# A second ring and a GpSimd precompute for the residual of a binary residual block

## The chip, the cores and the metric

The kernel runs on one core of a Trainium2 chip. The metric is device time in microseconds of one execution, the median of several runs.

## The reference

The input is 32 images of 128 channels by 32 x 32 pixels, fp32. Each is group-normalised (32 groups of 4 channels), then goes through two binary 2 x 3 convolutions with batch norms, and the normalised input and the input itself are added back. Cut to what matters:

```python
def _pad(x): return jnp.pad(x, ((0, 0), (0, 0), (0, 1), (1, 1)))
def _L0_conv_ref(x, ...):
    out = _conv(bsign(_pad(x)), bsign(w1))
    out = jax.nn.relu(_bn(out, gamma1, beta1, mean1, var1))
    out = _conv(bsign(_pad(out)), bsign(w2))
    out = _bn(out, gamma2, beta2, mean2, var2) + x
    return jax.nn.relu(out)
return x + _L0_conv_ref(_gn(x), ...)
```

## The kernel before

Channels lie on the 128 partitions, one image is 1024 fp32 elements per partition, and all 32 images stay in SBUF (xs). Every engine has its own program, a loop over steps t that keeps several images in flight, and semaphores order them; the order within each engine is written out by hand.

For an image i the work goes: two bn_stats and an aggregate (VectorE), every four images a fold over groups (VectorE) and a chain of nine tiny scalar steps on GpSimd (L598 to L622: neg_mean, variance, the power that gives rstd, y_scale, mean_shift) and z_bias (L631); sign of x - mean into padded planes (ScalarE, L271); convolution 0 on TensorE into a pair of PSUM banks; threshold, the sign that stands for relu and sign of the first batch norm (ScalarE, L286); convolution 1; residual (VectorE, L414), relu (ScalarE, L313), and the addition of x, after which the image is stored from xs.

A row pair of the output shares work. Even and odd output rows lie in the two banks ("by parity"). For an ordinary image TensorE multiplies the odd input plane once by the sum of the two row weights (shared, 3 matmuls, L721), ScalarE copies that bank to the other (seed, L299), and TensorE adds 6 matmuls (own, L739) over the differences of even and odd planes that VectorE makes (differences, L388). A plain image needs neither seed nor differences in layer 0 but 12 matmuls (products, L700). Plain are images 0 to 4, 8, 12, 16, 20 and 24 (L171).

residual(i) reads the two banks, scales them by y_scale and adds x in two instructions of 512 elements, one for each parity, and writes u, a ring of four images. relu multiplies u by rstd and adds z_bias, in place. The addition of x is add_input on GpSimd: for even images four tensor_tensor adds of 256 elements, for odd ones an accumulating DMA from u (L640). For the last five images GpSimd does half and VectorE the other half (finish, L437). Before residual(i) writes u, VectorE waits until image i - 4 is added. GpSimd's adds of an even image wait until the differences of layer 1 of step t are made.

A VectorE step t runs, in this order: differences(1, t-1); in every fourth step three fold instructions; a bn_stats; two fold instructions; residual(t-3); the other bn_stats; differences(0, t+1) where that image isn't plain; an aggregate. GpSimd's iteration t runs a part of the scalar chain and add_input(t-5). ScalarE's iteration t runs threshold(t-1), seed(0, t), sign(t+1), seed(1, t-2), relu(t-4).

Of the kernel before, what the change touches and what calls it, by code (L numbers as in the profile page):

```python
# [21 lines left out]
def bass_preact_binary_conv(nc, x, w, prm, out):  # L22
# [22 lines left out]
    CHAINS = ((0, 1), (1, 2), (2, 4), (4, 6), (6, 8))  # L45

    LAST_CHAIN = (2, 4)
    PLAIN = 0
    SEEDS = (B - 7, B - 3)
    WARM = 4  # L50
    TAIL = 5
    LATE = B - 2
    SLOTS = (BATCH, 2)
    DIFFS = (2, BATCH)
    Y_MAX = float(TAPS * C)
    assert C == P and HALF == 512 and B % BATCH == 0

# [3 lines left out]
    with ExitStack() as ctx:  # L61
# [10 lines left out]

        planes = [sb(f"planes{l}", [P, SLOTS[l], EROWS + HR, WP], BF16) for l in range(L)]
        diffs = [sb(f"diffs{l}", [P, DIFFS[l], 2, HR, WP], BF16) for l in range(L)]
        u = sb("u", [P, BATCH, PIX], F32)
        warm = sb("warm", [P, HALF], BF16)
        ones = sb("ones", [P, 1], BF16)
        prm_sb = sb("prm_sb", [P, 4, L], F32)
# [19 lines left out]
        statT = sb("statT", [P, SQ], F32)  # L98
        gsum = sb("gsum", [P, SQ // GROUP], F32)
        gstat = sb("gstat", [P, SQ], F32)  # L100
        gtmp = sb("gtmp", [P, 4, BATCH], F32)
        mean_shift = sb("mean_shift", [P, BATCH], F32)
        neg_mean = sb("neg_mean", [P, B], F32)
        rstd = sb("rstd", [P, B], F32)
        y_scale = sb("y_scale", [P, B], F32)
        z_bias = sb("z_bias", [P, B], F32)


# [24 lines left out]
        shared_done = [sem(f"shared_done{l}") for l in range(L)]  # L133
        seeded = [sem(f"seeded{l}") for l in range(L)]
        conv_done = [sem(f"conv_done{l}") for l in range(L)]
        u_ready = sem("u_ready")
        v_ready = sem("v_ready")
        out_ready = sem("out_ready")
# [5 lines left out]

        CLEARS = 3
        FOLD = 5
        SCAL = 9
        ADDS = 4
        HALVES = 2

# [17 lines left out]

        def plain(l, i):

            return l == 0 and (i < BATCH or (i % BATCH == PLAIN and i < B - BATCH))  # L171

        def paired(l, i):

# [73 lines left out]
        @block.scalar  # L248
        def _(act):
            act.dma_start(prm_sb[:], prm).then_inc(prm_loaded, 16)  # L250
            act.wait_ge(w_loaded[0], 16)
            nc.scalar.activation(w_sign[:, 0], w_raw[:, 0], ACT.Sign).then_inc(w_signed, 1)
            act.wait_ge(cleared, CLEARS)

            def sign_w2():

                act.wait_ge(w_loaded[1], 16)
                act.wait_ge(sign_ready, 1)
                nc.scalar.activation(w_sign[:, 1], w_raw[:, 1], ACT.Sign, scale=th_sign[:]).then_inc(w_signed, 1)

            def sign(i):

                if not has(i):
                    return
                if i < len(LAST_CHAIN) * BATCH:
                    act.wait_ge(scal_step, chain_scals(chain_of(i)) + 1)
                else:
                    act.wait_ge(scal_step, scals(i // BATCH) + 1)
                if i >= SLOTS[0]:
                    act.wait_ge(conv_done[0], i - SLOTS[0] + 1)  # L270
                nc.scalar.activation(even_odd(planes[0][:, i % BATCH]), by_parity(image(i)), ACT.Sign,  # L271
                                     bias=neg_mean[:, i:i + 1]).then_inc(planes_ready[0], 1)

            def threshold(i):

                if not has(i):
                    return
                q = i % 2
                act.wait_ge(conv_done[0], i + 1)
                if i == 0:  # L280
                    act.wait_ge(threshold_ready, 1)
                    act.wait_ge(pads_ready, 2)
                if i >= 2:
                    act.wait_ge(shared_done[1], i - 1)
                    act.wait_ge(diffs_ready[1], i - 1)
                nc.scalar.activation(even_odd(planes[1][:, q]), acc[0][:, q].rearrange("p e (r c) -> p e r c", c=W),  # L286
                                     ACT.Sign, bias=th_bias[:]).then_inc(planes_ready[1], 1)

            def seed(l, i):

                if not has(i):
                    return
                if plain(l, i):
                    return
                if l == 1 and i in range(*SEEDS):
                    return
                sums = bank(l, i)
                act.wait_ge(shared_done[l], paired(l, i))
                nc.scalar.copy(sums[:, 1, :], sums[:, 0, :]).then_inc(seeded[l], 1)  # L299

            def relu(i):

                if not has(i):
                    return
                act.wait_ge(bias_ready, i // BATCH + 1)
                if i == B - 1:
                    for h in range(HALVES):
                        act.wait_ge(tail_u, h + 1)
                        nc.scalar.activation(u[:, i % BATCH, half(h)], u[:, i % BATCH, half(h)], ACT.Relu, bias=z_bias[:, i:i + 1],
                                             scale=rstd[:, i:i + 1]).then_inc(tail_v, 1)  # L310
                    return
                act.wait_ge(u_ready, i + 1)
                nc.scalar.activation(u[:, i % BATCH, :], u[:, i % BATCH, :], ACT.Relu, bias=z_bias[:, i:i + 1],  # L313
                                     scale=rstd[:, i:i + 1]).then_inc(v_ready, 1)

            for t in range(-1, END):
                threshold(t - 1)
                seed(0, t)
                sign(t + 1)
                if t == 0:  # L320
                    sign_w2()
                seed(1, t - 2)
                relu(t - 4)

        @block.vector
        def _(dve):
# [63 lines left out]
            def residual(i):  # L390
# [2 lines left out]
                    return  # L393
                sums = bank(1, i)
                dve.wait_ge(conv_done[1], i + 1)
                dve.wait_ge(scal_step, scals(i // BATCH) + SCAL)
                if i >= BATCH:

                    wait_added(dve, i - BATCH)
                    if i - BATCH >= B - TAIL:  # L400
                        dve.wait_ge(tail_out, i - BATCH - (B - TAIL) + 1)
                if i == B - 1:
                    for h in range(HALVES):
                        rows = slice(h * (HR // HALVES), (h + 1) * (HR // HALVES))
                        for e in range(2):
                            ins = nc.vector.scalar_tensor_tensor(  # L406
                                out=by_parity(u[:, i % BATCH, :])[:, e, rows], in0=sums[:, e, :].rearrange("p (r c) -> p r c", c=W)[:, rows],
                                scalar=y_scale[:, i:i + 1], in1=by_parity(image(i))[:, e, rows], op0=ALU.mult, op1=ALU.add)
                        ins.then_inc(tail_u, 1)
                        if h == 0:  # L410
                            finish(i - 1)
                    return
                for e in range(2):
                    ins = nc.vector.scalar_tensor_tensor(  # L414
                        out=by_parity(u[:, i % BATCH, :])[:, e], in0=sums[:, e, :].rearrange("p (r c) -> p r c", c=W),
                        scalar=y_scale[:, i:i + 1], in1=by_parity(image(i))[:, e], op0=ALU.mult, op1=ALU.add)
                ins.then_inc(u_ready, 1)

            def late_seed(i):

# [9 lines left out]
            def finish(i):  # L430

                for h in range(0 if i == B - 1 else 1, HALVES):
                    if i == B - 1:
                        dve.wait_ge(tail_v, h + 1)
                    else:
                        dve.wait_ge(v_ready, i + 1)
                    nc.vector.tensor_tensor(xs[:, i, half(h)], xs[:, i, half(h)], u[:, i % BATCH, half(h)], ALU.add).then_inc(tail_out, 1)  # L437

            def early_moments(i, h=None):
                for n in range(2) if h is None else (h,):  # L440
# [97 lines left out]
        def _(pool):  # L538
# [59 lines left out]
            def scalar(n, b, c0=0):  # L598

                cols = slice(b * BATCH, (b + 1) * BATCH)  # L600
                sq, msq, var_eps, std = (gtmp[:, m, :] for m in range(4))
                if n == 0:
                    pool.wait_ge(fold_step, folds(b) + FOLD)
                    ins = nc.gpsimd.tensor_tensor(neg_mean[:, b * BATCH + c0:(b + 1) * BATCH], gstat[:, c0:BATCH], neg_share[:, c0:BATCH], ALU.mult)  # L604
# [7 lines left out]
                    ins = nc.gpsimd.tensor_scalar(var_eps, var_eps, 0.0, GN_EPS, ALU.max, ALU.add)  # L612
                elif n == 5:
                    ins = nc.gpsimd.tensor_tensor(rstd[:, cols], var_eps, neg_half[:], ALU.pow)  # L614
                elif n == 6:
                    ins = nc.gpsimd.tensor_tensor(std, var_eps, rstd[:, cols], ALU.mult)  # L616
                elif n == 7:
                    ins = nc.gpsimd.tensor_tensor(y_scale[:, cols], std, half_scale[:].to_broadcast([P, BATCH]), ALU.mult)
                else:
                    ins = nc.gpsimd.tensor_tensor(mean_shift[:], neg_mean[:, cols], rstd[:, cols], ALU.mult)  # L620
                ins.then_inc(scal_step, 1)
# [7 lines left out]
            def bias(b):  # L629

                nc.gpsimd.tensor_tensor(z_bias[:, b * BATCH:(b + 1) * BATCH], mean_shift[:], z_shift[:].to_broadcast([P, BATCH]), ALU.add).then_inc(bias_ready, 1)  # L631

            def add_input(i, h0, h1):

                if not 0 <= i < B - 1:
                    return
                if by_dma(i):
                    if h0 == 0:
                        pool.wait_ge(v_ready, i + 1)
                        pool.dma_start(image(i), u[:, i % BATCH, :], accum_op=ALU.add).then_inc(x_added[i % BATCH], 16)  # L640
                    return
                if h0 == 0:
                    pool.wait_ge(v_ready, i + 1)
# [2 lines left out]
                        pool.wait_ge(fold_step, folds((i + 7) // BATCH) + 2)  # L646
                for h in range(h0, min(h1, ADDS // HALVES) if i >= B - TAIL else h1):
                    xi = image(i)[:, half(h, ADDS)]
                    nc.gpsimd.tensor_tensor(xi, xi, u[:, i % BATCH, half(h, ADDS)], ALU.add).then_inc(out_ready, 1)  # L649

            scalars(0, 0, SCAL, CHAINS[2][0])
            first_neg_mean(3)
# [5 lines left out]
            for t in range(END + 1):  # L658
# [12 lines left out]
                if 2 <= b < NB and t % BATCH == 2:  # L671
                    scalars(b, 0, 1)
                add_input(t - 5, 2, ADDS)

        @block.tensor
        def _(pe):
# [102 lines left out]
```

## Time and profile before

| | before |
|---|---|
| median of 3 runs | 158.41 us (158.38 to 158.76) |
| profiled execution | 158.7 us, span 156.9 us |
| TensorE matmul busy | 142.1 us, 91% |
| VectorE busy | 142.7 us, 91% |
| ScalarE busy | 133.4 us, 85% |
| GpSimd busy | 98.0 us, 62% |
| granted TensorE clock, mean | 0.989 |

The span goes from the first to the last instruction of the profiled execution; its time has 1.8 us more around it. Busy shares are means over stages. DVE is VectorE, ACT ScalarE, POOL GpSimd, PE TensorE's matmuls, PEld its weight loads, SP the engine that issues loads and stores. An instruction's duration overlaps the next one's start a little, so slots are read from start to start.

### The profile page before, as it was taken

The page shows a single profiled execution, that of the slowest core. Times are in us where ns is not written, and L with a number is a line of the kernel's source. Part 1 is how long each engine was busy: PE and PEld are TensorE (multiplying, and loading weights), DVE is VectorE, ACT ScalarE, POOL GpSimd, SP SyncE. Part 2 cuts the span into 40 slices and gives each one's busy share as a digit, 9 for nine tenths or more (in the row PEclk, how much of TensorE's full clock was granted, in tenths as well). Part 3 has the DMA queues.
Part 4 walks back from the last instruction along what each step waited for, and adds up shares of the span by engine and source line. Part 5 has one row for each costly group of instructions (what it writes and reads, how often), then busy time and mean ns, then how long its engine had stood idle before and what let it go on. Part 6 is the DMA issues. An engine that isn't in the chain of part 4 may idle for free.

```text
span 156.9 us, 2339 instructions
## 1 busy us (share of the span) xinstructions
PE 142.1 (91%) x625; PEld 60.2 (38%) x625; DVE 142.7 (91%) x288; ACT 133.4 (85%) x150; POOL 98.0 (62%) x193
## 2 busy tenths in 40 slices
PE   7977799999899979999999999999999999999900
PEld 2223344434344424444444444444444434444300
DVE  2689999999999969999999999999999899997992
ACT  3427866899979999799999999999999999997860
POOL 0654721756489527893489439872889288927890
PEclk9999999999999999999999999999999999999995
DMA  5999999999999999469637855668366934693877
GB/s 151 305 418 414 387 399 411 410 382 394 277 380 417 307 267 367 161 119 334 194 140 134 291 114 243 139 233 187 140 196 186 281 143 150 148 316 57 353 285 298
DMA packets 12396, 41.31 MB, mean 263 GB/s; under 512 B 1504, under 2 KB 1504, under 8 KB 12384
## 3 DMA queue, kind: packets, MB, share of 16 engines
q1 hardware_dynamic: 10368, 34.35, 56.2%
q0 software_dynamic: 1872, 6.82, 22.6%
q8 instruction: 5, 0.08, 0.2%
q14 instruction: 7, 0.06, 0.1%
q10 hardware_dynamic: 144, 0.00, 0.1%
HBM read 17.57 MB, written 16.78 MB: 219 GB/s over the span
## 4 chain that ended last, share of the span: by engine, by line
PE 55%; DVE 19%; DMA 10%; issue 5%; POOL 4%; ACT 3%; SPq 1%; DVEq 1%; POOLq 0%; ACTq 0%
PE acc L739 31%; PE acc L721 16%; PE acc L700 9%; DVE bn L343 6%; DMA xs<-u 6%; DVE u L414 5%; DMA xs<-x 4%; DVE xs L437 2%; DVE diffs L388 2%; POOL xs L649 2%; ACT planes L286 1%; DVE stat L352 1%; DVE u L406 1%; ACT u L313 1%; ACT planes L271 1%
## 5 line engine op out<-in xcount | busy, mean ns | idle before, releaser
L739 PE MATMUL acc<-diffs,w_sign 128*128 128x512 bf16 x324 | 80.0, 383 | 0.8 <-DVE diffs L388 0.6
L649 POOL TENSOR_TENSOR xs<-xs,u 128x256 f32<-128x256 f32 x64 | 47.4, 773 | 22.3 <-DVE diffs L388 22.3
L739 PEld LDWEIGHTS acc<-diffs,w_sign 128*128 128x128 bf16 x324 | 30.8, 97 | 42.7 <-DVE diffs L388 4.0
L343 DVE BATCH_NORM_STATS2 bn<-xs 128x6 f32<-128x512 f32 x64 | 42.9, 679 | 3.4 <-DMA xs<-x 3.4
L721 PE MATMUL acc<-planes,w_sum 128*128 128x512 bf16 x162 | 44.5, 383 | 1.4 <-DVE u L414 1.4
L388 DVE TENSOR_TENSOR diffs<-planes 128x1088 bf16<-128x1088 bf16 x54 | 42.9, 794 | 2.4 <-ACT planes L286 2.0
L414 DVE SCALAR_TENSOR_TENSOR u<-acc,y_scale,xs 128x512 f32<-128x512 f32 x62 | 43.2, 738 | 1.6 <-DMA xs<-u 1.4
L271 ACT ACTIVATE planes<-xs,neg_mean 128x1024 bf16<-128x1024 f32 x32 | 36.9, 1154 | 3.8 <-POOL neg_mean L572 2.9
L313 ACT ACTIVATE u<-u,z_bias,rstd 128x1024 f32<-128x1024 f32 x31 | 38.5, 1242 | 0.9 <-DVE u L414 0.9
L286 ACT ACTIVATE planes<-acc,th_bias 128x1024 bf16<-128x1024 f32 x32 | 35.6, 1113 | 2.4 <-PE acc L700 1.5
L299 ACT COPY acc<-acc 128x512 f32<-128x512 f32 x50 | 29.4, 589 | 6.8 <-PE acc L721 6.8
L700 PE MATMUL acc<-planes,w_sign 128*128 128x512 bf16 x120 | 29.1, 383 | 3.4 <-ACT planes L271 3.4
L721 PEld LDWEIGHTS acc<-planes,w_sum 128*128 128x128 bf16 x162 | 15.7, 98 | 21.7 <-ACT planes L286 2.4
L700 PEld LDWEIGHTS acc<-planes,w_sign 128*128 128x128 bf16 x120 | 11.4, 97 | 18.5 <-ACT planes L271 3.1
L640 POOL DMA_DIRECT2D xs<-u x13 | 11.9, 916 | 1.8 <-POOL rstd L614 1.8
L604 POOL TENSOR_TENSOR neg_mean<-gstat,neg_share 128x4 f32<-128x4 f32 (+1 forms) x8 | 1.5, 192 | 16.7 <-DVE gstat L372 16.7
L614 POOL TENSOR_TENSOR rstd<-gtmp,neg_half 128x4 f32<-128x4 f32 x8 | 8.7, 1089 | 0.7
L683 PE MATMUL acc<-warm 128*128 128x512 bf16 x16 | 6.3, 578 | 1.2 <-DVE warm L327 1.2
L352 DVE BATCH_NORM_AGGREGATE stat<-bn 128x2 f32<-128x12 f32 x32 | 6.5, 204 | 0.3
L616 POOL TENSOR_TENSOR gtmp<-gtmp,rstd 128x4 f32<-128x4 f32 x8 | 6.2, 777 | 0.2
L437 DVE TENSOR_TENSOR xs<-xs,u 128x512 f32<-128x512 f32 x6 | 5.3, 890 | 1.0 <-ACT u L313 1.0
L612 POOL TENSOR_SCALAR gtmp<-gtmp 128x4 f32<-128x4 f32 x8 | 4.4, 554 | 0.7
(60 smaller groups left out, 44.3 us busy)
## 6 DMA issues: line engine op xcount, KB each, us to landing
xs<-x SPq DMA_DIRECT2D x31, 512.0 KB, 5.5
out<-xs SPq DMA_DIRECT2D x27, 512.0 KB, 3.1
xs<-u POOLq DMA_DIRECT2D x13, 512.0 KB, 5.7
out<-xs SPq DMA_DIRECT2D x10, 256.0 KB, 2.3
w_raw<-w SPq DMA_DIRECT2D x2, 384.0 KB, 6.3
xs<-x SPq DMA_DIRECT2D x2, 256.0 KB, 3.2
prm_sb<-prm ACTq DMA_DIRECT2D x1, 4.0 KB, 3.1
```

The lines of the kernel that those rows point to most:

```text
L271: nc.scalar.activation(even_odd(planes[0][:, i % BATCH]), by_parity(image(i)), ACT.Sign, bias=neg_mean[:, i:i + 1]).then_inc(planes_ready[ ...
L286: nc.scalar.activation(even_odd(planes[1][:, q]), acc[0][:, q].rearrange("p e (r c) -> p e r c", c=W), ACT.Sign, bias=th_bias[:]).then_inc ...
L299: nc.scalar.copy(sums[:, 1, :], sums[:, 0, :]).then_inc(seeded[l], 1)
L313: nc.scalar.activation(u[:, i % BATCH, :], u[:, i % BATCH, :], ACT.Relu, bias=z_bias[:, i:i + 1], scale=rstd[:, i:i + 1]).then_inc(v_ready, 1)
L343: ins = nc.vector.bn_stats(bn6[:, i % BATCH, h, :], image(i)[:, half(h)])
L388: nc.vector.tensor_tensor(diffs[l][:, q].rearrange("p e r c -> p e (r c)"), even, odd, ALU.subtract).then_inc(diffs_ready[l], 1)
L414: ins = nc.vector.scalar_tensor_tensor(out=by_parity(u[:, i % BATCH, :])[:, e], in0=sums[:, e, :].rearrange("p (r c) -> p r c", c=W), scal ...
L640: pool.dma_start(image(i), u[:, i % BATCH, :], accum_op=ALU.add).then_inc(x_added[i % BATCH], 16)
L649: nc.gpsimd.tensor_tensor(xi, xi, u[:, i % BATCH, half(h, ADDS)], ALU.add).then_inc(out_ready, 1)
L700: ins = nc.tensor.matmul(acc[0][:, i % 2, e, :], w_sign[:, 0, g * KW + k, :], row[:, :, k:k + W], start=(g + k == 0), stop=(g == 1 and k = ...
L721: ins = nc.tensor.matmul(sums[:, 0, :], w_sum[:, l, k, :], planes[l][:, i % SLOTS[l], EROWS:EROWS + HR, k:k + W], start=(k == 0), stop=(k ...
L739: ins = nc.tensor.matmul(sums[:, e, :], w_sign[:, l, e * KW + k, :], diffs[l][:, q, e, :, k:k + W], start=False, stop=(k == KW - 1), skip_ ...
```

## The change

GpSimd computes x * rstd + z_bias for a whole image, ordered by parity, into u (base, a tensor_scalar of 1024 elements). residual becomes one VectorE instruction of 1024 elements that adds the scaled PSUM banks to u in place. relu has no scale and bias any more; it reads u by parity and writes v, a second ring, in the order of pixels. Both rings hold three images. relu(i) waits until image i - 3 is added, in place of VectorE's wait; base(i) waits for relu(i - 3), for z_bias of its batch and for the differences of layer 1 of image i + 1. Two of the nine scalar steps go. Images 12 and 20 are no longer plain. The core of the diff:

```diff
-    PLAIN = 0
+    PLAIN = (0, 1, 2, 3, 4, 8, 16, 24)
+    RING = 3
-        u = sb("u", [P, BATCH, PIX], F32)
+        u = sb("u", [P, RING, PIX], F32)
+        v = sb("v", [P, RING, PIX], F32)
-        SCAL = 9
+        SCAL = 7
-            return l == 0 and (i < BATCH or (i % BATCH == PLAIN and i < B - BATCH))
+            return l == 0 and i in PLAIN
 # ScalarE, relu
-                act.wait_ge(bias_ready, i // BATCH + 1)
+                if i >= RING:
+                    wait_added(act, i - RING)
+                    if i - RING >= B - TAIL:
+                        act.wait_ge(tail_out, i - RING - (B - TAIL) + 1)
+                z = u[:, i % RING, :].rearrange("p (e r c) -> p e r c", e=2, c=W)
+                out_rows = by_parity(v[:, i % RING, :])
...
                 act.wait_ge(u_ready, i + 1)
-                nc.scalar.activation(u[:, i % BATCH, :], u[:, i % BATCH, :], ACT.Relu, bias=z_bias[:, i:i + 1],
-                                     scale=rstd[:, i:i + 1]).then_inc(v_ready, 1)
+                nc.scalar.activation(out_rows, z, ACT.Relu).then_inc(v_ready, 1)
 # VectorE, residual
                 dve.wait_ge(conv_done[1], i + 1)
-                dve.wait_ge(scal_step, scals(i // BATCH) + SCAL)
-                if i >= BATCH:
-
-                    wait_added(dve, i - BATCH)
-                    if i - BATCH >= B - TAIL:
-                        dve.wait_ge(tail_out, i - BATCH - (B - TAIL) + 1)
+                dve.wait_ge(base_ready, i + 1)
+                z = u[:, i % RING, :].rearrange("p (e s) -> p e s", e=2)
...
-                for e in range(2):
-                    ins = nc.vector.scalar_tensor_tensor(
-                        out=by_parity(u[:, i % BATCH, :])[:, e], in0=sums[:, e, :].rearrange("p (r c) -> p r c", c=W),
-                        scalar=y_scale[:, i:i + 1], in1=by_parity(image(i))[:, e], op0=ALU.mult, op1=ALU.add)
-                ins.then_inc(u_ready, 1)
+                nc.vector.scalar_tensor_tensor(out=z, in0=sums, scalar=half_scale[:], in1=z, op0=ALU.mult, op1=ALU.add).then_inc(u_ready, 1)
 # GpSimd
+            def base(i):
+
+                if not has(i):
+                    return
+                if i % BATCH == 0:
+                    pool.wait_ge(bias_ready, i // BATCH + 1)
+                if i >= RING:
+                    pool.wait_ge(v_ready, i - RING + 1)
+                pool.wait_ge(diffs_ready[1], min(i + 2, B))
+                nc.gpsimd.tensor_scalar(u[:, i % RING, :].rearrange("p (e r c) -> p e r c", e=2, c=W), by_parity(image(i)),
+                                        rstd[:, i:i + 1], z_bias[:, i:i + 1], ALU.mult, ALU.add).then_inc(base_ready, 1)
...
                 add_input(t - 5, 2, ADDS)
+                base(t - 2)
```

The last image is done in two halves, as before, with one residual instruction of 512 elements for each half in place of two of 256; the accumulating DMA and the adds read v in place of u.

## Rows read from the trace of the kernel before

**Rows 1.** The page's busy times: engine, us, share of the span, instructions.

```profile
PE 142.1 (91%) x625; PEld 60.2 (38%) x625; DVE 142.7 (91%) x288; ACT 133.4 (85%) x150; POOL 98.0 (62%) x193
```

**Rows 2.** The chain of waits in order of time: start us, us, what.

```profile
33.25 1.31 DVE u L414 x2
...
46.71 9.64 DMA xs<-u
...
59.16 1.50 PE acc L739 x6
...
140.24 1.32 PE acc L739 x6
...
149.78 0.79 DVE u L406 x2
```

**Rows 3.** A window of one batch: us, busy (instructions) by engine, clock, DMA.

```profile
core 0: us, PE busy (x) PEld busy (x) DVE busy (x) ACT busy (x) POOL busy (x), PEclk, DMA share, GB/s
92.50:109.20 16.70, 16.70 (x76) 7.22 (x75) 16.36 (x34) 16.45 (x20) 11.45 (x20) 1.00 0.65 190
```

**Rows 4.** Timeline from 79 to 96 us: start, us, engine, line, operation, idle before.

```profile
79.56 0.71 POOL L612 TENSOR_SCALAR gtmp<-gtmp 128x4 f32<-128x4 f32 x1
...
83.47 0.72 DVE L388 TENSOR_TENSOR diffs<-planes 128x1088 bf16<-128x1088 bf16 x1
...
83.85 1.16 ACT L271 ACTIVATE planes<-xs,neg_mean 128x1024 bf16<-128x1024 f32 x1
...
84.48 2.78 POOL L649 TENSOR_TENSOR xs<-xs,u 128x256 f32<-128x256 f32 x4
84.72 1.39 DVE L414 SCALAR_TENSOR_TENSOR u<-acc,y_scale,xs 128x512 f32<-128x512 f32 x2
...
86.63 1.22 DVE L388 TENSOR_TENSOR diffs<-planes 128x1088 bf16<-128x1088 bf16 x1
...
87.89 0.67 DVE L388 TENSOR_TENSOR diffs<-planes 128x1088 bf16<-128x1088 bf16 x1
88.07 1.16 ACT L271 ACTIVATE planes<-xs,neg_mean 128x1024 bf16<-128x1024 f32 x1
...
92.55 0.67 DVE L388 TENSOR_TENSOR diffs<-planes 128x1088 bf16<-128x1088 bf16 x1
...
93.39 2.79 POOL L649 TENSOR_TENSOR xs<-xs,u 128x256 f32<-128x256 f32 x4 [2.28 <-DVE diffs L388]
```

**Rows 5.** Groups by line and shape: operation, count | busy us, mean ns | idle before.

```profile
L313 ACT ACTIVATE u<-u,z_bias,rstd 128x1024 f32<-128x1024 f32 x31 | 38.5, 1242 | 0.9 <-DVE u L414 0.9
L271 ACT ACTIVATE planes<-xs,neg_mean 128x1024 bf16<-128x1024 f32 x32 | 36.9, 1154 | 3.8 <-POOL neg_mean L572 2.9 <-POOL neg_mean L604 0.8
...
L614 POOL TENSOR_TENSOR rstd<-gtmp,neg_half 128x4 f32<-128x4 f32 x8 | 8.7, 1089 | 0.7
...
L309 ACT ACTIVATE u<-u,z_bias,rstd 128x512 f32<-128x512 f32 x2 | 1.6, 814 | 1.1 <-DVE u L406 0.9
...
L604 POOL TENSOR_TENSOR neg_mean<-gstat,neg_share 128x4 f32<-128x4 f32 x6 | 1.1, 191 | 10.7 <-DVE gstat L372 10.7
...
L259 ACT ACTIVATE w_sign<-w_raw,th_sign 128x768 bf16<-128x768 f32 x1 | 0.9, 917 | 0.0
...
L252 ACT ACTIVATE w_sign<-w_raw 128x768 bf16<-128x768 f32 x1 | 0.8, 842 | 3.7 <-DMA w_raw<-w 3.7
...
L586 POOL TENSOR_SCALAR th<-bn_shift,th 128x1 f32<-128x1 f32 x1 | 0.3, 262 | 0.1
```

**Rows 6.** Timeline of the beginning, 29 to 57 us.

```profile
29.32 1.39 DVE L414 SCALAR_TENSOR_TENSOR u<-acc,y_scale,xs 128x512 f32<-128x512 f32 x2
...
30.60 0.20 POOL L631 TENSOR_TENSOR z_bias<-mean_shift,z_shift 128x4 f32<-128x4 f32 x1
...
56.47 1.41 DVE L414 SCALAR_TENSOR_TENSOR u<-acc,y_scale,xs 128x512 f32<-128x512 f32 x2 [1.35 <-DMA xs<-u]
```

**Rows 7.** Timeline of the end, 141 to 150 us.

```profile
141.65 2.78 POOL L649 TENSOR_TENSOR xs<-xs,u 128x256 f32<-128x256 f32 x4 [3.49 <-DVE diffs L388]
...
147.78 1.40 DVE L414 SCALAR_TENSOR_TENSOR u<-acc,y_scale,xs 128x512 f32<-128x512 f32 x2
```

## What the change does to the time: the prediction

> **What bounds the kernel now.** I read the busy shares first [rows 1]. TensorE and VectorE are both busy for 91% of the span and ScalarE for 85%; GpSimd looks half free. A share of the whole span hides which engine ends last in a stage, so the chain of waits came next [rows 2]. From 59.2 us to 142 us it is one unbroken row of matmuls, of which the first and the last sixes stand there; before that it runs through VectorE and through the landing of one accumulating transfer, and after 142 us through VectorE again. The third view, a window over one batch of four images in the middle [rows 3], shows how thin the margins are: of 16.70 us TensorE works 16.70, ScalarE 16.45, VectorE 16.36 (durations that overlap a little) and GpSimd 11.45. So the middle is bound by TensorE, with two engines one or two per cent behind it, and only GpSimd has room. The timeline of that stretch then gives the slots from one start to the next [rows 4].
>
> I call differences(1, ·) at the head of a VectorE step D1 and differences(0, ·) near its end D0.
>
> **What the change gives VectorE.** residual is two 512-element instructions now, one of 1024 later. In the chain two of 512 elements take 1.31 us and two of 256 take 0.79 [rows 2]: 0.655 and 0.395 each, so 1.02 ns an element and 0.135 us fixed, and 1024 elements come to 1.18 us: 0.13 saved per image. An ordinary step now runs from D1 at 83.47 to D1 at 87.89 us with 0.50 of stall in it (its D0 took 1.22, D1 0.72), thus 3.92 unstalled and 3.79 after; the step with the folds is 87.89 to 92.55, 4.66, thus 4.53 [rows 4]. Without stalls a batch with no plain image needs 3 x 3.79 + 4.53 = 15.9 us.
>
> **TensorE and ScalarE.** A six takes 1.32 us [rows 2], 0.22 a matmul: 16.5 us for a batch with a plain image (75), 15.84 without (72). Images 12 and 20 thus free 0.66 us of TensorE each, and cost VectorE one more D0 and ScalarE one more copy. ScalarE's two signs 83.85 and 88.07 [rows 4] show 4.22 us per image that isn't plain. The relu loses its scale operand; the two weight signs of equal size, 0.917 with one and 0.842 without [rows 5], price that at 0.075 us. So ScalarE needs 4 x 4.145 = 16.6 us in such a batch. Relieving TensorE is worth 0.1 us there, as ScalarE comes right behind; the new input order, strided on the way out and not in, I cost at nothing, as the sign L271, which reads strided rows of the same number, is not slower than L313 [rows 5].
>
> **What GpSimd gets.** Per image one tensor_scalar over 1024 elements with two per-channel operands; per batch two 4-element steps go. No such row exists. The fixed part is 0.26 us, from the 1-element tensor_scalar L586 with a per-channel operand [rows 5]. Per element the nearest rows are the adds: four of 256 elements in 2.79 us where nothing disturbs them [rows 4], 0.70 each; with 0.19 for a 4-element one [rows 5], 2.0 ns an element for two inputs. Upper end: 0.26 + 2.05 = 2.3 us. With one input stream half of that, 1.3 us. Lower end: ScalarE's slope on fp32 from SBUF, (1.242 - 0.814) / 512 = 0.84 ns [rows 5], 1.1 us. I take 1.2, nearer to one stream than to two, since the second stream is what the instruction lacks. The Trainium skill (GPSIMD Engine Reference, 3. Performance versus the Vector engine) calls a body of at most two operations bound by its port at 1.03 cycles an element, an estimate of 0.88 us plus the fixed part; by it the sum below would be about a microsecond lower, and no run here shows it yet.
>
> **Where that lies.** Not beside VectorE, although GpSimd is free: the two exclude each other when D1 or D0 runs. D0 at 86.63 met the last add of the group that began at 84.48 and took 1.22 us; the tensor_scalar of 4 elements at 79.56 met D1 and took 0.71, where a 4-element step like L604 takes 0.19 [rows 4, 5]. Each waits for the instruction that the other has running, to its end. The residual at 84.72 beside four adds is undisturbed, and so are they. So what is free for GpSimd in a step is the time from D1's end to D0: D0 begins 3.16 us after D1 now (83.47 to 86.63), 3.03 after the change, and D1 takes 0.72: 2.3 us.
>
> In a step with an even image GpSimd runs four adds, from 0.84 to 3.63 us after D1's start [rows 4], and then the base. D0 is wanted at 3.03, waits 0.60, and is through at 4.2. The base, queued by then, goes next, to 5.4, and the next D1, wanted at 4.25, waits for it. A stalled difference gives back 0.13 of its slot, so the step is 5.2 us instead of 3.8. In the next step the last scalars (var_eps, the 1.09 us power of L614 [rows 5]), the transfer's issue and the base follow each other, and the base meets D0: 4.7 us. The third is like the first, 5.2. In the fourth the base stands behind the fold and runs clear of D0: 4.65. Sum 19.7 us against 16.7. In a batch with a plain image the first step has no D0, D1 slips in between the fourth add and the base, and GpSimd runs one instruction behind from there: 3.5 + 3.85 + 4.7 + 5.35 = 17.4 us. VectorE's own slack (16.6 - 15.9) is used up in this; TensorE and ScalarE then idle, and the unplain images cost more than they free.
>
> **Beginning.** base(1) stands on GpSimd behind the whole scalar chain of batch 1, which ends with z_bias at 30.60 + 0.20; two removed steps bring that to 30.25. With the base it is 31.5, where residual(1) began at 29.32 [rows 6]: VectorE, in order, waits 2.1 us, with D0 and bn_stats behind it; the shorter instructions give back 0.7. So +1.4. The ring of three moves the wait for image 3's transfer (9.64 us to land [rows 2], 1.35 of it waited for [rows 6]) from VectorE to relu(6) on ScalarE, about the same size: +0.2 with the batch around it. Later transfers have two steps to land, as now.
>
> **End.** add_input(27) and base(30) wait for the last D1, then two adds and a base go before residual(30), and two more and another base before residual(31). With GpSimd's group at 141.65 to 144.43 and base(29) behind it, D1 slips 0.45; base(30) ends near 149.4 where residual(30) began at 147.78 [rows 7], and base(31) near 152.0 where residual(31) stands at 149.78 in the chain [rows 2]. Shorter pieces return 0.35. So +2.0.
>
> **Sum**, against the profiled execution's 158.7 us (span 156.9 and 1.8 around it): +1.4 beginning, +0.2 for the batch of image 8, +3.0 and +3.0 for those of 12 and 20, +0.7 for that of 16, +0.4 and +0.8 for the two last, where the bn_stats run out and VectorE has more room, +2.0 end: +11.5, 170.2 us. The median of the runs is 0.3 lower, so 170.
>
> **Rivals.** (a) The base runs at the two-input rate, 2.3 us. Then GpSimd has its 11.45 us a batch [rows 3], less about one for the two steps that go, and 9.2 for the bases, 19.6 in all, and seven or eight differences in between cost it about half a microsecond each of their 0.72: 23 us a batch, some 4 above my sum for six batches, and 4 more at the two ends: 198 us. For it speaks that the adds' rate is the only one shown; against, the second stream. (b) Faster: the conflicts stay inside VectorE's slack. That is decided at one place, the even step: if adds and base together stay under about 2.8 us past D1 (a base under 0.3 us), or the base doesn't hold the next D1, TensorE stays the bound. Then the two batches give 0.1 each, the 1.35 us wait on VectorE goes, the end gets 0.5 shorter: 156.4 us. Against it: the tensor_scalar that was blocked by D1 [rows 4], and the 2.79 us that the adds alone take of 2.3. (c) Only half of the stalls appear, because VectorE and GpSimd drift into an order in which the base falls behind bn_stats and residual: about 165 us; this belongs to the forecast's own range, 163 to 178. (d) One instruction across two PSUM banks saves nothing: 0.13 for each of 32 images where VectorE is the bound, 173 us, also inside.
>
> **How the numbers follow.** Forecast with (c) and (d): 0.63. Rival (a), with rates between 1.5 and 2.3 us a base: 0.18. Rival (b) and what lies near no change: 0.19, of which faster 0.12, within 0.3% 0.06 and just slower 0.01. A difference of 0.3%, 0.5 us, is about what a measurement of this kernel can tell from none. Slower in all: 0.82. The range goes from 159, which leaves out most of (b), to 194, which leaves out the slowest quarter of (a).
>
> **What would show it.** Right: the base's row near 1.2 us; D0 and D1 well above 0.72 on the mean; GpSimd over 130 us busy; TensorE waiting for differences in the middle; the chain there running through VectorE and GpSimd; residual(1) waiting for the base. Wrong: differences that stall no more than now and an unbroken TensorE chain (b); a base above 2 us with VectorE waiting for it (a). The sum fails above all if the base's price or the order of waiting instructions at the shared access is other than I read it.

## The result, and the profile after

The changed kernel takes 177.81 us (median, 177.64 to 178.08) where the one before takes 158.4: a ratio of 1.122, 95% interval 1.117 to 1.126. The profiled execution's span is 176.1 us, 19.2 more than before. The forecast was 170, slower, with a range of 159 to 194. Medians and ranges are of all runs; ratios leave out the slow ones, those over 1.5% above the fastest of the same kernel.

The page of the changed kernel: busy times, then the chain's shares by engine and by line, then groups (as in [rows 1] and [rows 5]).

```profile
PE 143.0 (81%) x619; PEld 58.1 (33%) x619; DVE 151.6 (86%) x257; ACT 130.8 (74%) x152; POOL 144.1 (82%) x209
...
POOL 67%; DVE 13%; issue 11%; DMA 3%; PE 1%; ACT 1%; SPq 1%; POOLq 0%; DVEq 0%; ACTq 0%
...
L652 POOL TENSOR_TENSOR xs<-xs,v 128x256 f32<-128x256 f32 x64 | 50.5, 820 | 5.2 <-DVE diffs L394 4.7
...
L394 DVE TENSOR_TENSOR diffs<-planes 128x1088 bf16<-128x1088 bf16 x56 | 50.8, 914 | 0.5 <-ACT planes L288 0.4
L412 DVE SCALAR_TENSOR_TENSOR u<-acc,half_scale,u 128x1024 f32<-128x1024 f32 x31 | 39.4, 1271 | 12.8 <-POOL u L633 12.5
L633 POOL TENSOR_SCALAR u<-xs,rstd,z_bias 128x1024 f32<-128x1024 f32 x32 | 49.0, 1530 | 0.8
...
L320 ACT ACTIVATE v<-u 128x1024 f32<-128x1024 f32 x31 | 32.8, 1057 | 3.6 <-DVE u L412 3.2
```

GpSimd went from 98 to 144 us. TensorE, which carried the chain through the whole middle, has 1% of it left; GpSimd has 67%. "Busy 82%" does not look like a full engine at first sight; that GpSimd carries the time is seen in the chain, which walks through it instruction by instruction. A stretch of that chain, in order of time (start, us, what; [rows 2] before):

```profile
63.98 3.27 POOL xs L652 x4
67.25 1.66 POOL u L633
69.00 0.23 POOL gtmp L607
69.31 1.03 POOL rstd L609
70.34 0.28 issue
70.64 0.94 POOL xs L643
71.59 1.25 POOL u L633
```

It is GpSimd's program read aloud: adds, base, scalars, transfer, base. "issue" is time in which GpSimd waited for nothing that the profile shows, the gap between two of its instructions. The windows give three batches (columns as in [rows 3]): those of images 12, 16 and 28.

```profile
62.90:82.26 19.36, 16.86 (x72) 6.57 (x72) 18.68 (x30) 16.82 (x21) 17.97 (x23) 1.00 0.60 172
82.26:101.06 18.80, 17.03 (x75) 7.07 (x75) 17.55 (x30) 16.08 (x20) 17.41 (x23) 1.00 0.57 168
138.52:156.81 18.29, 14.98 (x66) 6.08 (x67) 14.10 (x17) 12.81 (x15) 17.00 (x21) 1.00 0.57 168
```

GpSimd is busy 17.0 to 18.0 us in each, and the rest is its gaps. The other engines vary (VectorE 18.7 to 14.1) and the length hardly follows. In the timeline of the first of the three the two engines can be seen to hold each other up (as in [rows 4]):

```profile
62.90 0.67 DVE L394 TENSOR_TENSOR diffs<-planes 128x1088 bf16<-128x1088 bf16 x1
...
66.71 1.13 DVE L394 TENSOR_TENSOR diffs<-planes 128x1088 bf16<-128x1088 bf16 x1
...
67.25 1.66 POOL L633 TENSOR_SCALAR u<-xs,rstd,z_bias 128x1024 f32<-128x1024 f32 x1
...
69.02 1.28 DVE L412 SCALAR_TENSOR_TENSOR u<-acc,half_scale,u 128x1024 f32<-128x1024 f32 x1 [0.57 <-POOL u L633]
...
71.57 1.85 DVE L394 TENSOR_TENSOR diffs<-planes 128x1088 bf16<-128x1088 bf16 x1
...
73.70 3.32 POOL L652 TENSOR_TENSOR xs<-xs,v 128x256 f32<-128x256 f32 x4
...
75.73 0.70 DVE L394 TENSOR_TENSOR diffs<-planes 128x1088 bf16<-128x1088 bf16 x1
...
76.48 1.13 DVE L394 TENSOR_TENSOR diffs<-planes 128x1088 bf16<-128x1088 bf16 x1
...
77.01 1.66 POOL L633 TENSOR_SCALAR u<-xs,rstd,z_bias 128x1024 f32<-128x1024 f32 x1
...
77.71 0.97 DVE L370 TENSOR_TENSOR stat<-stat,mean_sq 128x4 f32<-128x4 f32 x1
...
80.23 1.20 POOL L633 TENSOR_SCALAR u<-xs,rstd,z_bias 128x1024 f32<-128x1024 f32 x1
...
81.51 0.78 POOL L601 TENSOR_SCALAR gtmp<-gstat 128x4 f32<-128x4 f32 x1
81.52 0.71 DVE L394 TENSOR_TENSOR diffs<-planes 128x1088 bf16<-128x1088 bf16 x1
...
82.26 0.67 DVE L394 TENSOR_TENSOR diffs<-planes 128x1088 bf16<-128x1088 bf16 x1
```

The base at 80.23 is alone and takes 1.20 us. The one at 77.01 waited for D1 (76.48, itself held up by the last of the adds that began at 73.70) and took 1.66; behind it a 4-element addition of the fold took 0.97. The 32 bases took 49.0 us, 1.53 each, where 1.20 undisturbed would come to 38.4: 10.6 us more on the engine that carries the chain. The other way round the base holds up D1 less often than the schedule had it: of the twelve D1 from 62.90 to 114.64 it held two (71.57 and 109.73), six waited for a fourth add, and four ran clear.

Measured between the D1 that open the batches, the 19.2 us are: 3.1 up to step 7, 0.6 in the batch of image 8, 2.65 in that of 12, 2.1 in that of 16, 2.65 in that of 20, 2.0 in that of 24, 2.85 in that of 28, and 3.2 from there to the end.

### The profile page after: what moved, and what is told of

Same layout as the page of the kernel before. It is cut to its first block, busy times and chain, and to the rows that moved or that the text cites. A ratio compares the mean times of both kernels' runs of the same rounds, so it can differ in the third digit from the quotient of the medians.

```text
span 176.1 us, 2350 instructions
## 1 busy us (share of the span) xinstructions
PE 143.0 (81%) x619; PEld 58.1 (33%) x619; DVE 151.6 (86%) x257; ACT 130.8 (74%) x152; POOL 144.1 (82%) x209
## 4 chain that ended last, share of the span: by engine, by line
POOL 67%; DVE 13%; issue 11%; DMA 3%; PE 1%; ACT 1%; SPq 1%; POOLq 0%; DVEq 0%; ACTq 0%
POOL u L633 24%; POOL xs L652 22%; POOL xs L643 6%; DVE bn L349 5%; POOL rstd L609 4%; DMA xs<-x 3%; POOL gtmp L601 3%; POOL gtmp L603 2%; DVE diffs L394 2%; DVE xs L432 1%; POOL mean_shift L611 1%; POOL gtmp L607 1%; POOL neg_mean L599 1%; POOL z_bias L622 1%; PE acc L743 1%
## 5 line engine op out<-in xcount | busy, mean ns | idle before, releaser
L743 PE MATMUL acc<-diffs,w_sign 128*128 128x512 bf16 x336 | 83.1, 384 | 7.3 <-DVE diffs L394 4.2
L652 POOL TENSOR_TENSOR xs<-xs,v 128x256 f32<-128x256 f32 x64 | 50.5, 820 | 5.2 <-DVE diffs L394 4.7
L394 DVE TENSOR_TENSOR diffs<-planes 128x1088 bf16<-128x1088 bf16 x56 | 50.8, 914 | 0.5 <-ACT planes L288 0.4
L412 DVE SCALAR_TENSOR_TENSOR u<-acc,half_scale,u 128x1024 f32<-128x1024 f32 x31 | 39.4, 1271 | 12.8 <-POOL u L633 12.5
L633 POOL TENSOR_SCALAR u<-xs,rstd,z_bias 128x1024 f32<-128x1024 f32 x32 | 49.0, 1530 | 0.8
L320 ACT ACTIVATE v<-u 128x1024 f32<-128x1024 f32 x31 | 32.8, 1057 | 3.6 <-DVE u L412 3.2
L704 PE MATMUL acc<-planes,w_sign 128*128 128x512 bf16 x96 | 23.1, 383 | 4.1 <-ACT planes L273 4.1
L643 POOL DMA_DIRECT2D xs<-v x13 | 12.1, 932 | 1.8 <-POOL rstd L609 1.8
L370 DVE TENSOR_TENSOR stat<-stat,mean_sq 128x4 f32<-128x4 f32 (+2 forms) x11 | 6.6, 603 | 0.4
L432 DVE TENSOR_TENSOR xs<-xs,v 128x512 f32<-128x512 f32 x6 | 5.5, 937 | 0.9 <-ACT v L320 0.9
```

The costliest lines, as they stand in the source:

```text
L320: nc.scalar.activation(out_rows, z, ACT.Relu).then_inc(v_ready, 1)
L394: nc.vector.tensor_tensor(diffs[l][:, q].rearrange("p e r c -> p e (r c)"), even, odd, ALU.subtract).then_inc(diffs_ready[l], 1)
L412: nc.vector.scalar_tensor_tensor(out=z, in0=sums, scalar=half_scale[:], in1=z, op0=ALU.mult, op1=ALU.add).then_inc(u_ready, 1)
L633: nc.gpsimd.tensor_scalar(u[:, i % RING, :].rearrange("p (e r c) -> p e r c", e=2, c=W), by_parity(image(i)), rstd[:, i:i + 1], z_bias[:, ...
L652: nc.gpsimd.tensor_tensor(xi, xi, v[:, i % RING, half(h, ADDS)], ALU.add).then_inc(out_ready, 1)
L704: ins = nc.tensor.matmul(acc[0][:, i % 2, e, :], w_sign[:, 0, g * KW + k, :], row[:, :, k:k + W], start=(g + k == 0), stop=(g == 1 and k = ...
```

## The experiments

Two theories were open. G: GpSimd's own program is full, and its work together with the differences that hold it up sets the 19 us of a batch. V: VectorE's stalled differences set it, as the recorded schedule had it. Beneath both lies a question that the trace of before could only suggest: whether it is the shared access or simply the length of the base.

**The plain images alone.**

```diff
-    PLAIN = (0, 1, 2, 3, 4, 8, 16, 24)
+    PLAIN = (0, 1, 2, 3, 4, 8, 12, 16, 20, 24)
```

> The changed kernel with images 12 and 20 plain again, as before. Two theories of the 19 us a batch. G: GpSimd's own program is full, and its work with the differences that hold it up sets the batch; then a D0 less in two batches saves what it held up GpSimd, 0.56 us each (the batches of 12 and 20 took 19.36, those with a plain image 18.80): 177.8 - 1.1 = 176.7 us. V: VectorE's stalled differences set the batch, as in the recorded schedule (19.7 without, 17.4 with a plain image): 177.8 - 4.6 = 173.2 us.

177.01 us (176.59 to 177.55), 0.8 less than the changed kernel. The ratios' intervals overlap (1.117 [1.110, 1.123] and 1.122 [1.117, 1.126]), so the size is read from the traces: the batches of 12 and 20 took 18.9 us in place of 19.36, those of 8 and 16 18.8 as before. G's figure, not V's.

**The base in four pieces.**

```diff
-                nc.gpsimd.tensor_scalar(z, by_parity(image(i)), ...).then_inc(base_ready, 1)
+                for e in range(2):
+                    for r in range(0, HR, HR // 2):
+                        ins = nc.gpsimd.tensor_scalar(z[:, e, r:r + HR // 2], by_parity(image(i))[:, e, r:r + HR // 2], ...)
+                ins.then_inc(base_ready, 1)
```

> base in four instructions of 256 elements, so that a difference waits for a quarter at most. V (VectorE's stalls set the batch): D1 waits up to 0.4 us and not 1.2, about 1 us less in each of two or three places a batch, some 12 us in all: about 166 us. G (GpSimd's serial work sets it): three more fixed parts of about 0.2 us an image, 4 x 0.6 us a batch, and more differences get in between: 190 us or more.

205.98 us (two runs). A row of its timeline, and its group on VectorE:

```profile
74.57 2.16 POOL L636 TENSOR_SCALAR u<-xs,rstd,z_bias 128x256 f32<-128x256 f32 x4
...
L412 DVE SCALAR_TENSOR_TENSOR u<-acc,half_scale,u 128x1024 f32<-128x1024 f32 x31 | 39.8, 1283 | 43.7 <-POOL u L636 43.7
```

Four undisturbed quarters take 2.16 us, 0.96 more than one whole base. Over 32 images that is 31 us of GpSimd's time, and the kernel lost 28. V fell with this: D1 did get shorter (0.98 to 0.83 us on the mean), and the time rose. The quarters also price an element: (1.20 - 0.54) / 768 = 0.86 ns, with 0.32 us fixed.

**A quarter of the base.**

```diff
+                rows = HR if i < RING else HR // 4
-                nc.gpsimd.tensor_scalar(z, by_parity(image(i)), ...)
+                nc.gpsimd.tensor_scalar(z[:, :, 0:rows], by_parity(image(i))[:, :, 0:rows], ...)
```

> base covers a quarter of the rows from image 3 on, the rest of u is left as it was (that part of the computation is left out). It should take about 0.5 us where 1.2 was. G: 0.7 us less of GpSimd's serial work an image, 2.8 a batch and more for what is held up less: 16.4 or below, so TensorE is the bound again, 159 to 162 us. V: 0.7 us less only where a base meets a difference, two or three times a batch, about 11 us: 167 us.

163.40 us (two runs, 163.24 and 163.56): between the two figures and nearer to G's. The batches from that of image 8 to that of 20 came to 16.8 to 17.3 us; the chain lies on TensorE, VectorE and GpSimd by turns (28, 27 and 22%).

**A base that reads nothing.** In two lengths: a memset of 1024 elements, and one of 1324, which takes as long as the real base.

```diff
-                nc.gpsimd.tensor_scalar(u[...], by_parity(image(i)), rstd[:, i:i + 1], z_bias[:, i:i + 1], ALU.mult, ALU.add).then_inc(base_ready, 1)
+                nc.gpsimd.memset(u_long[:, i % RING, :], 0.5).then_inc(base_ready, 1)
```

> base is a memset of the same 1024 elements, which reads nothing, so the residual is not added (that part is left out). If what costs is the access that GpSimd's reads and the differences share, base should no longer be held up (mean 1.53 us falls to its unstalled time) and D1 should come back from 0.98 towards 0.75 us, and the time falls by the 0.33 us of 32 bases and the stalls with them: below 167 us. If the access plays no part and only the length of the instruction counts, a memset of about 1 us leaves some 174 us.

160.51 us (158.87 to 161.27): the shared access, not the length alone.

> As the base that only writes, but with 1324 elements, so that one takes about 1.2 us, as long as the undisturbed base of the changed kernel (1.195 us), and still reads nothing (the residual is left out). If the access shared with the differences is most of the loss, this stays near 164 us: 160.5 and 0.25 us more of GpSimd's work an image, half of it hidden. If the length of the work on GpSimd is most of it, it comes near 170 us or above.

163.26 us (162.76 to 163.85), 14.5 us less than the changed kernel, with the same order, the same waits and an instruction as long. Groups and timeline of the long memset:

```profile
L395 DVE TENSOR_TENSOR diffs<-planes 128x1088 bf16<-128x1088 bf16 x56 | 46.8, 842 | 0.7 <-ACT planes L289 0.7
...
L634 POOL MEMSET u<- 128x1324 f32 x32 | 40.6, 1270 | 0.4
```

```profile
63.34 1.20 POOL L634 MEMSET u<- 128x1324 f32 x1
...
64.03 0.67 DVE L395 TENSOR_TENSOR diffs<-planes 128x1088 bf16<-128x1088 bf16 x1
...
72.08 1.20 POOL L634 MEMSET u<- 128x1324 f32 x1
...
72.83 0.16 DVE L371 TENSOR_TENSOR stat<-stat,mean_sq 128x4 f32<-128x4 f32 x1
```

D1 at 64.03 runs through a memset in 0.67 us, and the fold's 4-element addition in 0.16 beside one, where it took 0.97 beside a base. So the access to SBUF that a reading GpSimd instruction and a VectorE instruction with two SBUF inputs exclude each other from is worth 14.5 of the 19.4 us, and the quarter of a microsecond between the two memsets (0.95 and 1.20 us) only 2.7 us over 32 images.

GpSimd does not get free by this. The chain of the long memset still lies on it for 64%, close to the 67% of the changed kernel, but its batches of 12 and 16 take 16.8 us, about TensorE's length in the kernel before: the share names the path, not its price. Of the 4.0 us by which its profiled span (160.9) exceeds that of before, 0.9 has come by the D1 at 110.18 (109.26 before); the rest falls in the last steps, and no run takes it apart.

**The base beside the old residual.** The kernel before, with the base into a spare tensor.

```diff
+                nc.gpsimd.tensor_scalar(spare[:, i % 3, :].rearrange(...), by_parity(image(i)),
+                                        rstd[:, i:i + 1], z_bias[:, i:i + 1], ALU.mult, ALU.add).then_inc(base_ready, 1)
...
                 add_input(t - 5, 2, ADDS)
+                base(t - 2)
```

> The kernel before, with the base computed as well, at the same place on GpSimd, into a spare tensor that nobody reads; VectorE's residual keeps its two instructions and waits for no base (only the last additions to x do). If VectorE's wait for the base (12.5 us in the changed kernel) is what costs, this stays below 165 us. If GpSimd's full program and the shared access cost it, the batches come to 19.5 us or more, as the two scalar steps stay and VectorE gains nothing: 175 to 182 us, less the 2 us of residual(1) at the beginning.

178.39 us (177.87 to 178.67), ratio 1.122 [1.118, 1.126]; the batches from that of image 8 to that of 24 took 18.5 to 19.8 us. Its chain by engine:

```profile
POOL 72%; issue 9%; DVE 7%; DMA 3%; PE 2%; POOLq 2%; ACT 1%; SPq 1%; DVEq 0%
```

No VectorE instruction waits for this base before the end, and it costs what the whole change costs. The 12.5 us that residual waits for the base in the changed kernel, the largest new wait on VectorE there, are thus a sign and not the cause.

**What the other parts are worth.** Images 12 and 20 not plain in the kernel before:

> The kernel before with images 12 and 20 not plain, nothing else changed. TensorE is freed of 0.66 us in each of the two batches, ScalarE gets one more copy (0.52) and VectorE one more D0 (0.63). By the slots of the kernel before, ScalarE then needs 16.9 us in these two batches where TensorE needed 16.7: 0.2 us slower each, 158.8 us, not to be told from no change. If TensorE alone bounds the middle, 1.3 us faster: 157.1.

159.66 us (158.57 to 160.85), ratio 1.006 [1.002, 1.011]: slower by little more than the noise. A window of its batch of image 12:

```profile
59.94:77.07 17.13, 16.54 (x72) 6.71 (x72) 17.03 (x35) 17.04 (x21) 11.87 (x20) 1.00 0.77 239
```

17.13 against 16.70: TensorE gets room, and ScalarE (17.04) and VectorE (17.03) are full. One residual instruction in the kernel before:

```diff
-                for e in range(2):
-                    ins = nc.vector.scalar_tensor_tensor(out=by_parity(u[:, i % BATCH, :])[:, e], ...)
-                ins.then_inc(u_ready, 1)
+                nc.vector.scalar_tensor_tensor(out=u[:, i % BATCH, :].rearrange("p (e s) -> p e s", e=2), in0=sums,
+                    scalar=y_scale[:, i:i + 1], in1=image(i).rearrange("p (e s) -> p e s", e=2),
+                    op0=ALU.mult, op1=ALU.add).then_inc(u_ready, 1)
```

> The kernel before with residual in one VectorE instruction of 1024 elements and no base: x is added in the order of pixels and the result is not put back in that order (that part of the computation is left out). VectorE gains 0.13 us an image. TensorE bounds the middle, so only the beginning and the end gain, about 0.8 us: 157.6 us. If VectorE were the bound throughout, 4 us faster: 154.5.

Ratio 0.988 [0.976, 0.999], which rests on two of four runs (156.3 and 157.7 us); the other two took 159.3 and 160.9, above the 158.8 of the kernel before. The 0.8 us expected lies inside the interval, and the 4 of a VectorE bound just outside it; sign and size stay open.

**Base first.** base(t - 2) at the head of GpSimd's iteration.

```diff
                 b = (t + 2) // BATCH
+                base(t - 2)
...
                 add_input(t - 5, 2, ADDS)
-                base(t - 2)
```

> The changed kernel with base at the head of GpSimd's iteration, ahead of the scalar steps and the adds. residual(1) no longer stands behind the scalar chain of batch 1: the 2.1 us of VectorE's wait there should go. G: the sum of GpSimd's work is the same, so the batches stay at 18.8 to 19.4 us: 175.5 us in all. V: base, 1.2 us, then fits between D1 and D0 and the adds (0.7 each) hold up less: 17.5 us a batch, 168 us.

173.72 us (172.92 to 174.02). D1 of step 5 came 2.2 us earlier (32.24 against 34.40), as expected; that is more than half of the gain. The batch of image 8 took 19.5 us, those of 12 to 20 18.4 to 18.6, a little under G's and far above V's. Another order takes 0.4 to 0.8 us off each of these batches; most of what GpSimd has to do and to wait for stays.

**GpSimd relieved.** All additions but the last five as accumulating transfers:

```diff
-            return i % 2 == 1 and i < B - TAIL
+            return i < B - TAIL
```

> The changed kernel with the even images too added by an accumulating DMA (all but the last five), so that GpSimd issues a transfer of 0.93 us in place of four adds of 0.72. G: 1.9 us less of GpSimd's work in two images of four and no add for a difference to wait for, 19.1 - 3.8 - 0.5 = 14.8 us a batch, below TensorE and ScalarE at 16.6; what stays is the beginning and the end (2 to 3 us each): 162 us. If twice the accumulating transfers make relu wait for the ring of three, above 166 us.

163.83 us (162.95 to 164.10). Taking some 4 us of adds from GpSimd per batch takes 14 us from the kernel: G's direction, 1.8 us short of its size. A rival is not excluded by this run alone, as the adds hold up differences too. The transfers' landing now has 12% of the chain. And with base first and the plain images back:

> The changed kernel with all additions but the last five by accumulating DMA (that alone gave 163.8 us), base at the head of the iteration, and images 12 and 20 plain. The beginning loses its 2.1 us; the middle is at TensorE's and ScalarE's 16.6 us a batch or a little above; the end stays as late as in the changed kernel: 161.5 us, still slower than before. If base ahead of the transfers' issue makes the transfers and relu late, 164 us or more.

167.20 us (165.71 to 167.45), the second figure. Its longest waits (waiting <- awaited: us, times, longest):

```profile
POOL u L633 <- DVE diffs L394: 38.1, 22, 4.0
DVE diffs L394 <- ACT planes L288: 14.5, 21, 2.2
ACT v L320 <- DMA xs<-v: 13.5, 11, 2.8
```

base waits for its differences with the transfer's issue queued behind it, so the transfers start late and relu waits for the ring; their landing (xs<-v) has 26% of the chain. The batches of images 8 and 12 take 19.8 and 19.6 us, later ones 16.6 and 16.5. No version that computes the whole result beats the kernel before.

## Why the prediction came out as it did

**The base's price: right.** Taken at 1.2 us, 1.20 undisturbed. Its parts were off in opposite ways, 0.32 us fixed for 0.26 and 0.86 ns an element for 0.92, so that the total came out so exactly is in part luck. The Trainium skill (GPSIMD Engine Reference, 3. Performance versus the Vector engine) has 1.03 cycles an element for such a body, 0.86 ns at the 1.2 GHz of that page's specifications; the measured slope agrees.

**That its place is not free: right, and shown.** The forecast of a slower kernel rested on the exclusion between reading GpSimd instructions and the differences. The memset of equal length gives 14.5 us back. Which of the two waits for the other was half wrong: see the next step.

**The batches: the step that failed.** I read the length of a batch off VectorE's steps, and let GpSimd run "one instruction behind" where a D0 fell away. For the two batches without a plain image that gave +3.0 us each, measured +2.65, and the nearness is luck: the four steps were put at 5.2, 4.7, 5.2 and 4.65 us and took 3.81, 4.86, 4.91 and 5.78 (D1 at 62.90, 66.71, 71.57, 76.48 and 82.26). In the even step I let the base go ahead of the next D1. In the trace D1 goes between the fourth add and the base, the base waits for it, residual waits for the base (0.57 us at 69.02), and the lag comes out in the step with the folds.

For the batch of 16 the schedule gave +0.7, measured +2.1; for that of 24 +0.4, measured +2.0; for that of 28, where "VectorE has more room", +0.8, measured +2.85. In all three I let room on VectorE shorten a batch that GpSimd bounds. My schedule of a plain batch began with GpSimd in step and ended with it behind, and I took that first lap for the steady one instead of carrying the lag into the next: its second step, put at 3.85, took 4.96 (D1 at 85.48 and 90.44).

GpSimd's own row would have said so. The sum that I made for rival (a) with 2.3 us, and never for my own 1.2, is 11.45 - 1 + 4 x 1.2 + 7.5 x 0.5 = 19.0 us, an estimate with the half microsecond for each hold taken over; measured are 18.1 to 19.36 for the batches of 12 to 28. With the 2.16 us of the base in four it gives 22.8, and the batch of 12 took 22.83 there (D1 at 68.43 and 91.26). The batches of 16, 24 and 28 account for 5.05 of the 7.7 us by which the sum of 11.5 fell short of the span's 19.2.

**The unplain images: right in sign.** They cost some 0.8 us here (177.81 against 177.01), where the forecast's +3.0 and +0.7 made them 4.6 for the two, and 1.0 in the kernel before (0.6%). The gain of 0.1 each that I gave them when nothing stalls was wrong: the batch was 0.4 us longer there.

**Beginning: half right.** residual(1) waited for base(1) just as worked out:

```profile
30.55 2.38 POOL L633 TENSOR_SCALAR u<-xs,rstd,z_bias 128x1024 f32<-128x1024 f32 x2
...
31.86 1.28 DVE L412 SCALAR_TENSOR_TENSOR u<-acc,half_scale,u 128x1024 f32<-128x1024 f32 x1 [2.13 <-POOL u L633]
```

2.13 us against 2.1. But +1.4 became +3.1, since what the four shorter residuals gave back, 0.5 us for the 0.7 forecast, was taken up by two waits that I had not counted: residual(0) waited 0.5 us too, and the fold in step 6 was held up by a base for 0.8 us. The batch of image 8 came to +0.6 for +0.2; of the transfer's wait that was to move to relu(6), 0.40 us came there.

**End: right in kind, too small.** Two bases late before the last two residuals, +2.0 forecast, and about +3.2 from the D1 of step 31 on, of which the trace shows this much:

```profile
165.93 1.28 DVE L412 SCALAR_TENSOR_TENSOR u<-acc,half_scale,u 128x1024 f32<-128x1024 f32 x1 [1.17 <-POOL u L633]
...
168.99 0.75 DVE L407 SCALAR_TENSOR_TENSOR u<-acc,half_scale,u 128x512 f32<-128x512 f32 x1 [1.18 <-POOL u L633]
```

**VectorE's gain right, ScalarE's too small, both hidden.** residual's slot is 1.19 us (31.86 to the bn_stats at 33.05), forecast 1.18. relu fell from 1.242 to 1.057 us, 0.185 where I had put 0.075 for a scale operand; the bias operand, the other tile or the new order of access may account for the rest, which no run separates.

**Rivals.** (a) had the wrong price and the right way of counting. (b) is refuted by the time, but not by the sign that was named for it: in the even steps of the batches of 12 to 20 the base did not hold the next D1, and TensorE still didn't stay the bound, since GpSimd's program with its waits was longer. (c) is refuted in its price, as no batch of the middle came below 18.1 us, though an order near the one it named did appear: in the even steps the base runs beside a bn_stats. (d) is refuted by the slot of 1.19.

## What to carry to other kernels

An engine with idle time is not a free place for work if its instructions exclude another engine's: count what both need of the shared access in one batch, and set that sum against the bound. Make that count for the engine that receives the work, at its own busy time plus what holds it up, before any schedule step by step; and carry a schedule over two batches, since a lag at the end of the first is the start of the second. A control that writes as long as the real instruction but reads nothing separates the access from the length in a single run.

## What the runs showed that I had not expected

A 4-element VectorE addition with two SBUF inputs (the fold's L370) is held up like the big differences: 0.97 us beside a base, 0.16 beside a memset. Six of them cost 4.9 us of VectorE's time, and none stood in my schedule. Splitting a GpSimd instruction in four costs 0.32 us for each further piece, a quarter of the whole base, so smaller pieces are no way to share the access here. And a memset beside a difference disturbs neither: D1 stays at 0.67 and the memset at 1.20 us.
